# FFN's second set of tiles prepared alone, VectorE for GpSimd in the add of attention's result, and later places for the choice

## The diff under test

- SEND_FIRST becomes 8: eight sends fewer ahead of GpSimd's tile adds, and so eight more in `table_pool`.
- The four big adds leave GpSimd; VectorE makes them (`add_x`).
- VectorE divides, adds, measures and scales set 1 alone, with the division of set 2 ahead of set 1's scale, normalises set 1, and takes the dots of set 0; then it divides sets 3 and 4, adds and measures sets 2 to 4, with the dots of set 1 ahead of their scale, and then normalises and scores tiles 10 to 24 one by one.
- ScalarE has two roots for these tiles where it had one: one after the gelus of c = 1 in set 0, the other ahead of tile 3's keep_turned and copy in set 0. The later roots and their counts are renumbered. `first_root` has eight columns.
- The choice's first two places move from set 1's up-products to its down-products, the last from set 3's up-products to set 2's last down-product.

```diff
-SEND_FIRST, SEND_NORMED, SEND_FFN = 16, 1, 3
+SEND_FIRST, SEND_NORMED, SEND_FFN = 8, 1, 3

-CHOICE_AT = ((1, "up", 2), (1, "up", 6), (2, "up", 1), (2, "up", 4), (2, "up", 7), (2, "down", 1), (2, "down", 3), (3, "up", 2))
+CHOICE_AT = ((1, "down", 0), (1, "down", 1), (2, "up", 1), (2, "up", 4), (2, "up", 7), (2, "down", 1), (2, "down", 3), (2, "down", 4))

     def ffn_pool(p):
         send_words(p, 0, SEND_FIRST)
-        p.wait_ge(x_in, STORE * (1 + SETS))
-        for i in range(1, SETS):
-            p.wait_ge(acc_normed, i + 1)
-            p.tensor_tensor(xa[:, set_of(i), :], xa[:, set_of(i), :], acc3[:, set_of(i), 0:D], ALU.add).then_inc(x1_made, 1)

     def ffn_vector(v):
+        def add_x(i):
+            v.wait_ge(acc_normed, i + 1)
+            v.tensor_tensor(xa[:, set_of(i), :], xa[:, set_of(i), :], acc3[:, set_of(i), 0:D], ALU.add).then_inc(x1_made, 1)
...
         v.wait_ge(added["a"], PAIRS)
-        inverse(v, rest)
-        for i in range(1, SETS):
-            divided(v, set_of(i)).then_inc(acc_normed, 1)
-        for i in range(1, SETS):
-            v.wait_ge(x1_made, i)
-            measure(range(i * U5, (i + 1) * U5))
-        v.wait_ge(vector_step, vn.n)
-        norm_sums(v, rest)
-        norm_scale(v, 3, rest)
+        inverse(v, set_of(1, SETS - 1))
+        divided(v, set_of(1)).then_inc(acc_normed, 1)
+        add_x(1)
+        v.wait_ge(x1_made, 1)
+        measure(range(U5, 2 * U5))
+        v.wait_ge(vector_step, vn.n)
+        norm_sums(v, set_of(1))
+        divided(v, set_of(2)).then_inc(acc_normed, 1)
+        norm_scale(v, 3, set_of(1))
         v.wait_ge(norm_ready, 3)
         for t in range(U5, 2 * U5):
             norm(t)
         v.wait_ge(ffn_in, FFN_IN)
-        for t in range(NT):
-            if t + 2 * U5 < NT:
-                norm(t + 2 * U5)
+        for t in range(U5):
+            dot(t)
+        for i in range(3, SETS):
+            divided(v, set_of(i)).then_inc(acc_normed, 1)
+        for i in range(2, SETS):
+            add_x(i)
+        for i in range(2, SETS):
+            v.wait_ge(x1_made, i)
+            measure(range(i * U5, (i + 1) * U5))
+        v.wait_ge(vector_step, vn.n)
+        norm_sums(v, rest)
+        for t in range(U5, 2 * U5):
+            dot(t)
+        norm_scale(v, 4, rest)
+        v.wait_ge(norm_ready, 4)
+        for t in range(2 * U5, NT):
+            norm(t)
             dot(t)

     def ffn_scalar(a):
-                if i == 0 and c == 5:
-                    norm_root(a, 3, set_of(1, SETS - 1))
+                if i == 0 and c == 1:
+                    norm_root(a, 3, set_of(1))
             for t in range(i * U5, (i + 1) * U5):
+                if t == 3:
+                    norm_root(a, 4, set_of(2, SETS - 2))
                 if t == NT - 3:
-                    norm_root(a, 4, set_of(0, SETS - 1))
+                    norm_root(a, 5, set_of(0, SETS - 1))
```

More of the change, by code:

```diff
@@ L165, in build @@
     stats = base.tile("stats", [NP, NT, 6])
-    first_root, first_exp = (base.tile(n, [1, 1]) for n in ("first_root", "first_exp"))
+    first_root, first_exp = base.tile("first_root", [1, 8]), base.tile("first_exp", [1, 1])
     mean, var, tmp25, rstd, nmr = (base.tile(n, [NP, NT]) for n in ("mean", "var", "tmp25", "rstd", "nmr"))
@@ L578, in norm_root @@
     def norm_root(a, n, at):
-        a.activation(first_root[:, :], ones[0:1, 0:1], ACT.Sqrt)
+        a.activation(first_root[:, n:n + 1], ones[0:1, 0:1], ACT.Sqrt)
         a.wait_ge(var_ready, n)
@@ L1300, in ffn_vector @@
     def ffn_vector(v):
-        rest = set_of(1, SETS - 1)
+        rest = set_of(2, SETS - 2)
         def measure(tiles):
@@ L1313, in dot, with norm @@
                                    accum_out=w_dot[:, t:t + 1]).then_inc(dotted, 1)
-        v.wait_ge(added["a"], PAIRS)
-        inverse(v, rest)
-        for i in range(1, SETS):
+        def add_x(i):
+            v.wait_ge(acc_normed, i + 1)
+            v.tensor_tensor(xa[:, set_of(i), :], xa[:, set_of(i), :], acc3[:, set_of(i), 0:D], ALU.add).then_inc(x1_made, 1)
+        def norm(t):
+            v.tensor_scalar(acc_cols(t, D), flat(xa, t), rstd[:, t:t + 1], nmr[:, t:t + 1], ALU.mult, ALU.add).then_inc(x_normed, 1)
+        v.wait_ge(added["a"], PAIRS)
+        inverse(v, set_of(1, SETS - 1))
[7 more added lines that the diff above has]
+        norm_scale(v, 3, set_of(1))
+        v.wait_ge(norm_ready, 3)
+        for t in range(U5, 2 * U5):
+            norm(t)
+        v.wait_ge(ffn_in, FFN_IN)
+        for t in range(U5):
+            dot(t)
+        for i in range(3, SETS):
             divided(v, set_of(i)).then_inc(acc_normed, 1)
-        for i in range(1, SETS):
+        for i in range(2, SETS):
+            add_x(i)
+        for i in range(2, SETS):
             v.wait_ge(x1_made, i)
@@ L1344, in ffn_vector @@
                 norm_sums(v, set_of(0, SETS - 1))
-                norm_scale(v, 4, set_of(0, SETS - 1))
-                v.wait_ge(norm_ready, 4)
+                norm_scale(v, 5, set_of(0, SETS - 1))
+                v.wait_ge(norm_ready, 5)
                 for t in range(U5):
@@ L1360, in ffn_vector @@
         norm_sums(v, set_of(SETS - 1))
-        norm_scale(v, 5, set_of(SETS - 1))
-        v.wait_ge(norm_ready, 5)
+        norm_scale(v, 6, set_of(SETS - 1))
+        v.wait_ge(norm_ready, 6)
     def ffn_scalar(a):
-        a.activation(first_root[:, :], ones[0:1, 0:1], ACT.Gelu_apprx_tanh)
+        a.activation(first_root[:, 0:1], ones[0:1, 0:1], ACT.Gelu_apprx_tanh)
         a.wait_ge(ffn_in, FFN_IN)
@@ L1435, in table_pool @@
     def table_pool(p):
-        p.wait_ge(norm_ready, 5)
+        p.wait_ge(norm_ready, 6)
         p.memset(acc[:, :], 0.0).then_inc(pool_ready, 1)
@@ L1540, in relation_scalar @@
     def relation_scalar(a):
-        a.wait_ge(norm_ready, 5)
+        a.wait_ge(norm_ready, 6)
         for i in range(NT):
@@ L1550, in relation_scalar @@
         a.copy(r_t[:, :, :], ps[:, 0, 0:2 * EXP].rearrange("p (k e) -> p k e", k=2)).then_inc(rt_copied, 1)
-        a.activation(first_root[:, :], ones[0:1, 0:1], ACT.Sqrt)
+        a.activation(first_root[:, 0:1], ones[0:1, 0:1], ACT.Sqrt)
     def relation_tensor(t):
@@ L1610, in route_scalar @@
         a.activation(prob[:, :, :], logit[:, :, :], ACT.Exp).then_inc(prob_exp, 1)
-        a.activation(first_root[:, :], ones[0:1, 0:1], ACT.Gelu)
+        a.activation(first_root[:, 0:1], ones[0:1, 0:1], ACT.Gelu)
     def route_tensor(t_eng):
@@ L1684, in route_vector @@
             if k == 0:
-                norm_scale(v, 6, every)
+                norm_scale(v, 7, every)
             v.wait_ge(vector_step, vn.n)
```

10 lines of the change are left out of this document (3 added, 7 removed).

## The computation

```python
x = x + gat(layernorm(x), edges, W, a_l, a_r)            # attention over neighbours, 4 heads
x = x + ffn(layernorm(x), wr, br, w1, b1, w2, b2)        # only the 1561 best scored nodes are changed
x = x + relation_gnn(layernorm(x), src, dst, edge_type)  # 4 relations, mean over neighbours, relu
x = x + moe(layernorm(x), router_w, mw1, mb1, mw2, mb2)  # 8 experts, top 2
```

## Where the time went without the edit

| | |
|---|---|
| median of 3 runs | 1909.75 us (1907.54 to 1911.23) |
| profiled execution, time | 1906.33 us |
| profiled execution, span | 1904.4 us |
| busy: TensorE, VectorE, ScalarE, GpSimd | 1430.0, 1225.3, 606.2, 1329.3 us |
| shares of the chain that ended last: GpSimd, TensorE, VectorE | 35%, 27%, 17% |
| TensorE's mean granted clock | 0.869 |

### One profiled run, no edit

How to read it: one execution, slowest core, us unless ns; L and a number is a source line. 1 busy time by engine, 2 the same in 40 slices (tenths; PEclk the granted TensorE clock), 3 DMA queues, 4 the chain that set the end, 5 groups by cost and what they waited for, 6 DMA issues and landing times.

```text
span 1904.4 us, 23016 instructions
## 1 busy us (share of the span) xinstructions
PE 1430.0 (75%) x6382; PEld 967.0 (51%) x6382; DVE 1225.3 (64%) x2866; ACT 606.2 (32%) x1753; POOL 1329.3 (70%) x1335
## 2 busy tenths in 40 slices
PE   5566567778888887767999977666666667786993
PEld 3233246556555555545886434434433333375992
DVE  6999977788988987747334115454444444477655
ACT  0687411136666664132323320000000000015435
POOL 0688577777777777779886727777777777723666
PEclk9799778989999999888999988898876777656996
DMA  4011143445644444310201565333333333314556
GB/s 96 10 32 32 18 106 106 107 105 134 146 117 120 119 116 106 107 26 1 66 1 24 142 178 172 106 105 106 106 105 105 105 105 105 106 36 134 155 155 186
DMA packets 110952, 186.05 MB, mean 98 GB/s; under 512 B 31578, under 2 KB 78125, under 8 KB 110701
## 3 DMA queue, kind: packets, MB, share of 16 engines
q0 software_dynamic: 56480, 134.84, 27.6%
q1 hardware_dynamic: 54349, 49.75, 9.3%
HBM read 152.80 MB, written 31.43 MB: 97 GB/s over the span
## 4 chain that ended last, share of the span: by engine, by line
POOL 35%; PE 27%; DVE 17%; issue 13%; DMA 7%; DVEq 0%; ACT 0%; POOLq 0%; SPq 0%; ACTq 0%
POOL gath L934 32%; DVE hot_c L675 6%; PE ps L980 5%; DMA gath<-y_tab,index_b 5%; PE ps L1455 5%; PE ps L1419 4%; PE ps L1404 3%; PE ps L1893 3%; PE ps L1904 3%; DVE hot_r L666 2%; POOL slot_tab_b L762 1%; DMA gath<-h_tab,index_a 1%; DVE acc L970 1%; DVE junk_d L1312 1%; PE ps L1629 1%
## 5 line engine op out<-in xcount | busy, mean ns | idle before, releaser
L980 PE MATMUL ps<-gath,hot 128*125 128x260 f32 (+1 forms) x1808 | 598.7, 471 | 289.9 <-DVE gath L1019 96.9
L980 PEld LDWEIGHTS ps<-gath,hot 128*125 128x125 f32 x1808 | 365.3, 222 | 482.5 <-DMA gath<-y_tab,index_b 193.6
L934 POOL DMA_INDIRECT gath<-h_tab,index_a x464 | 446.9, 963 | 149.6 <-issue 138.3
L934 POOL DMA_INDIRECT gath<-y_tab,index_b x440 | 416.1, 946 | 166.8 <-issue 119.7
L970 DVE TENSOR_TENSOR acc<-acc,ps 125x257 f32 (+1 forms) x672 | 284.6, 424 | 317.8 <-PE ps L980 279.3
L707 PE MATMUL ps<-hot_c,pay 125*128 125x440 f16 (+1 forms) x901 | 195.4, 370 | 63.4 <-ACT pay L696 59.3
L762 POOL DMA_INDIRECT slot_tab_b<-sent_word_b,sent_to_b x136 | 167.3, 1230 | 36.3 <-issue 36.3
L752 POOL DMA_INDIRECT slot_tab<-sent_word,sent_to x102 | 130.2, 1277 | 81.6 <-DVE sent_to L514 50.8
L696 ACT ACTIVATE pay<-hot_r,plan_b 125x128 f16<-125x128 f16 x578 | 172.0, 386 | 0.0
L707 PEld LDWEIGHTS ps<-hot_c,pay 125*128 125x128 f16 x901 | 87.9, 101 | 162.7 <-ACT pay L696 80.8
L1019 DVE TENSOR_TENSOR gath<-gath,ps 128x1024 f32<-128x1024 f32 x116 | 136.0, 1214 | 0.0
(11 more groups left out here) (360 smaller groups left out, 1980.0 us busy)
## 6 DMA issues: line engine op xcount, KB each, us to landing
y_tab<-ybuf SPq DMA_DIRECT2D x25, 448.0 KB
y_slots<-y_buf SPq DMA_DIRECT2D x64, 128.0 KB
gath<-h_tab,index_a POOLq DMA_INDIRECT x464, 2.8
gath<-y_tab,index_b POOLq DMA_INDIRECT x440, 2.8
h_tab<-hbuf SPq DMA_DIRECT2D x25, 113.8 KB
xa<-in_x SPq DMA_DIRECT2D x1, 2800.0 KB
xa<-in_x SPq DMA_DIRECT2D x5, 560.0 KB
xn_tab<-acc SPq DMA_DIRECT2D x5, 560.0 KB
```

Source lines behind the costliest of these rows:

```text
L934: p.indirect_dma_start(gath[:, ring(k) + s, 0:width], None, table, bass.IndirectOffsetOnAxis(ap=index[g][:, col:col + 1], axis=0)).then_in ...
L980: ins = t.matmul(sum_p(g, q, width), hot[:, s, :], gath[:, s, 0:width], start=(e == 0), stop=(e == n - 1))
```

## Timing with the edit

Change in run time: -1.4%.

| | before | after |
|---|---|---|
| median, both measured side by side | 1909.07 us (1907.54 to 1911.23, 4 runs) | 1884.25 us (1882.52 to 1884.76, 4 runs) |
| profiled execution, time | 1906.33 us | 1882.52 us |
| profiled execution, span | 1904.4 us | 1880.6 us |
| set 0's first up-product to the table's first turn | 831.75 to 1033.46 = 201.7 us | 831.38 to 1009.79 = 178.4 us |
| SyncE's read of the words | 1124.70 us | 1101.03 us |

The ratio is 0.9863, with a 95% interval of 0.985 to 0.9875; a second measurement of the two gave 0.9866 (0.9849 to 0.9882), 1882.19 us against 1908.01. The prediction was 1888.4 us (1883.3 to 1893.5), 21.3 us less than before. Measured: 23.8 us less in the profiled executions, 24.8 and 25.8 us in the medians of the two measurements, and 0.9863 x 1909.07 = 1882.9 us by the ratio (26.2 us less), just under the range.

The account below looks back on a forecast made before the run. TensorE was taken as last to arrive from 869 to 1125. Gain 24.4 - 0.1 - 1.0 - 2.0 = 21.3 us took the profiled 1906.33 to 1885.0; adding 3.4 for the median gave 1888.4 us, range 1883.3 to 1893.5.

Parts of the forecast that it names:

- the second root: ScalarE's root behind tile 2's copy: waits for the remaining sets' variance at 863.8, holding TensorE's turn of tile 9, 1.0 us.
- GpSimd's list: FFN, between tiles 21 and 22: statistics wait for GpSimd's b2 add of tile 19, costing 2.0 us, bounds 0 and 3.5.
- the way from the profiled execution to the median: Whole kernel: the runs' median lies 3.4 us above the profiled time, so 1885.0 becomes 1888.4 us.
- The part that goes: TensorE in the FFN: tile 5's wait 20.1, low clock 2.8 and wait at the choice's first step 1.5 go, 24.4 us.
- The first root: ScalarE between set 0's gelus of c = 1 and c = 2: no slack, costs TensorE 0.1 us, bounds 0 and 2.
- The choice: Choice steps at later places in TensorE's order: all hidden, first wanted at 888.9, VectorE ready at 883 to 886.
- check of totals: VectorE's FFN work added up from old durations: it finishes at 882 to 885, against 896.6 before.
- (a): ScalarE comes back late from a root, up to 2 and 3 us: gain 16 to 19 us; chance 0.12.
- (c): VectorE is the bound, its adds colliding with GpSimd's: 5 to 10 us at the choice's first three steps; chance 0.04.
- (d): Table stage: the eight deferred sends end after SyncE wants them, costing only if 15 us late; chance 0.02 with (e).
- (e): Tile 5's wait returns at tile 10's turn, no gain; needs VectorE 19 us later than counted; chance 0.02 with (d).
- (b): GpSimd, not TensorE, sets the FFN's end, 14 to 17 us of its lead left: 1893 to 1896 us; chance 0.06.

Follow-up runs that it names:

- c = 1 run: Changed kernel with GpSimd making the four big adds, VectorE dividing all four sets first, set 1's root kept behind c = 1: ratio 0.9934, 1895.71 us.

## Afterwards

### Why the prediction was right in kind and too small

Three steps of the prediction failed, all in size and none in kind: the price of the second root (1.0 us, measured 0), the price of GpSimd's list (2.0 us, measured 0.81), and the way from the profiled execution to the median (3.4 us, measured 1.7). What is left of the difference, 1 to 2.4 us, no trace shows.

- **The part that goes** (20.1 + 2.8 + 1.5 = 24.4 us): right. The wait and the low clock are absent in the trace, of the choice's wait at most 0.26 us is left, and the FFN is 23.3 us shorter: 24.4 - 0.81 - 0.26.
- **VectorE's order up to tile 5**: right to 0.1 us on its own start (variance of set 1 5.7 us behind the first division, as predicted).
- **The first root** (0.1): right, and the statement that each late microsecond there is TensorE's was shown by the c = 1 run (14.6 us late, 14.39 us of wait). The drain that the Trainium skill states in "ScalarE: Activation LUTs", What ACT_TABLE_LOAD costs, does not show in the change either: the load at 837.89 takes 1.28 us and the gelu begins at 839.18.
- **The second root** (1.0): this is one mis-sized term. The variance came at 861.4, not 863.8 (0.4 of the difference is the earlier start of the stage), so the wait was 0. The step that failed is "up to 3 us" for GpSimd's adds meeting divisions and adds of VectorE: the two divisions took 3.40 us for 2.85 and the three adds 5.34 for 4.35, 1.5 us in all, and the normalisations before them 0.7 us less than priced. On the old clock the variance came at 861.8, one of the three microseconds; ScalarE had tile 8's turn copied 1.1 us before TensorE wanted tile 9's. The rest of the clash was paid by GpSimd, whose sends stretched from 1.20 to 2.23 us (847.02). The spread of the dots that I took the 3 us from has the right mechanism, but a dot that meets a tile add loses a larger share (0.41 to 0.76 us) than a long instruction does (1.45 to some 1.75).
- **GpSimd's list** (2.0): mis-sized, measured 0.81 and 0.85 in two traces. I took 2.24 us for a tile from the mean over the old loop; from tile 10 on it was 2.15. Tile 10 came at 865.5 in place of 867.3, with 0.90 us of wait. The b2 loop was 923.74 - 902.47 = 21.3 us earlier, not 18.5 (923.74 is the first b2 add before). Relative to TensorE, 24.75 us earlier at its last set's down-products (1016.20 in the earlier trace rows, now 991.45), it was 3.5 us late, less the 2.8 us of cover: 0.7.
- **From the profiled execution to the median** (3.4 added): this failed too. It was the distance of three runs' median from the profiled run of before; the median of the changed kernel lies 1.7 us above its profiled run in the first measurement and 0.4 below it in the second. 1.7 of the 4.1 us between the predicted 1888.4 and the median of 1884.25 are this. The other 2.5 are the gain in the profiled executions (23.8 for 21.3): 2.2 are the two terms above, 0.1 the first root's, 0.4 is attention's end, that much earlier in this trace, and the 0.26 us at the choice go the other way. The 1 to 2.4 us by which the medians and the ratio moved more than the traces are explained by no term and stay open; it is they that put 1882.9 under the range, whose lower end had all of the 24.4 us and 2 us of scatter. A possible part of them: set 0's first up-product starts anywhere from 830.0 to 832.1 us in the traces of these kernels, which differ in nothing ahead of it but the number of sends, so attention's end scatters by that much from one execution to the next.
- **The choice**: hidden, as written, but by next to nothing. The dots ended at 886.1 (882 to 885 by the check of totals) and the count was ready at 887.4 (883 to 886 predicted), where TensorE came to its place at 887.2 to 887.46. In the second trace of the changed kernel the count was ready at 886.31 and TensorE there at 886.68. The 3 to 6 us of cover in the sum were not there: 1.4 because TensorE itself came earlier, the rest because VectorE's work took 55.2 us where the check of totals had 50.8 to 53.5. Its twenty normalisations and twenty-five dots took 30.7 us for 28.8, its divisions and adds 13.1 for 11.5; the check had left out what the text above it says of GpSimd's adds beside them.
- **A slip in the signs**: an FFN shorter by 21.3 us ends at 1012.2, not at about 1011; it ended at 1009.79.
- **The rivals**: (a), (c), (d) and (e) did not occur; (b) occurred in the small, 0.81 us, and becomes the bound as soon as GpSimd starts later (sixteen sends: 9.75 us). What came nearest is the outcome given 0.03, more than 25 us: the gain was 24.8 and 25.8 us by the medians.

What the parts are worth, from the runs: the add on VectorE alone 16.4 us of the wait for tile 5, of which 8.9 come back at GpSimd's list unless eight sends go to the table stage; the choice's places about 15 us of the new kernel's time; set 1 alone 5 to 7 us. The parts do not add up: with eight sends, set 1 alone and the choice's places already there, the add on VectorE and the earlier root are worth only 7.4 us of the FFN.

### What to carry to other kernels

A change that lets the bounding engine run earlier is worth only as much as every list that it meets later is also early: here the choice's places, left where they were, took 15 us back, and GpSimd's sixteen sends 12. For ScalarE's root this is not shown: no run has VectorE's adds with set 1 alone and the root still behind c = 5. By the rows of before (root possible 14.8 us after the first up-product, so at some 846.2) tile 5 would be ready at about 847.6, just in time, but VectorE would stand some 7 us for the root, and the choice has no cover for that; this is an estimate. Price a large add on GpSimd not by its own duration alone but also by the small two-input VectorE instructions that will run beside it. Make the sum against a profiled execution, and compare it with the difference of profiled executions; the distance from it to a median of three or four runs went from -0.4 to 3.4 us here, and is scatter rather than a term.

### What the runs showed of the hardware that was not expected

- A VectorE instruction with two SBUF inputs that meets a large GpSimd add ends with that add: sums over 125 x 5 took 2.92 and 2.91 us beside adds of 2.86 us, 0.15 to 0.17 without; a dot took 3.09 us beside one, 0.41 alone. Statistics (one input) took 1.73 us for five in either case. Beside an add the sums took up to seventeen times as long as without one. The Trainium skill, "GPSIMD Engine Reference", Key points, has GpSimd share its SBUF interfaces with VectorE and contend with two-input instructions, and these traces agree.
- It works the other way as well: GpSimd's sends, 1.18 us each, took 2.23 to 2.50 us while VectorE ran its 1.49 us divisions and adds (the trace of before has it too, 2.49 us at 835.12).
- GpSimd's first add behind a row of sends started 6.7 to 7.7 us after the last send in every version in which its operands were ready by then, whatever the number of sends (eight or sixteen) and the size of the add.
- TensorE's clock stood at 0.50 (1.2 GHz) behind waits of 4.86 and 14.09 us, and the product behind the first of them took 6.17 us in place of 3.62; behind waits of 3.76 and 4.61 us the product took 4.90 and 4.97 us.
